# Message scatters behind all gathers and puts, and a last stage that waits for its own scatters alone

## What was changed

The summed messages stay in SBUF (`x_src`, free by then). Scatters of the first 8 edge groups are issued one at a time, after every fourth put; those of the other 25 follow the last put. The last stage waits for the puts and then, node group by node group, until the count of landed scatters has reached a number worked out from `dst` early in the kernel (each edge group whose least `dst` lies below the node group's end counts). `c2` is added to Y on VectorE, in the dense stages and the edge stage, and `c1` is corrected for it once. VectorE scales the fourth columns of the first 84 node groups, GpSimd those of the other 14. Buffers move to make room, and the loops of the last stage are unrolled.

```diff
+    EARLY_A2 = 8
+    HELPED = 84
-        to_a0, to_a1, to_y, to_a2 = (sb(n, [P, T], I32) for n in ("to_a0", "to_a1", "to_y", "to_a2"))
+        to_a0, to_a1, to_y = (sb(n, [P, T], I32) for n in ("to_a0", "to_a1", "to_y"))
+        to_a2 = dst_i
-        four = [part(x_src, 4 * D * n, (4, D)) for n in range(RO)]
+        four = [part(x_dst, 4 * D * n, (4, D)) for n in range(RO)]
 # SyncE
             def store_y(g):
-                wait(sp, aN, g.k + 1)
+                wait(sp, dC, g.k + 1)
...
             for n in range(R):
                 sp.wait_ge(y_put[n], moved(1, edge(n)))
-                sp.wait_ge(added[n], moved(3, edge(n)))
+            sp.wait_ge(aU, 3 * G)
...
+            def load_a2(g):
+                needed = sp.value_load(need_row[0:1, g.k:g.k + 1], min_val=16 * W, max_val=16 * T)
+                sp.wait_ge(a2_added, needed)
...
             def next_ya(g):
                 wait(sp, oTp, g.k - RO + 1)
                 wait(sp, oR, g.k - RO + 1)
-                load_ya(g)
+                load_y(g)
+                load_a2(g)
 # GpSimd
+            def add_messages(s):
+                sums_ready(2, s)
+                if s.k:
+                    pool.wait_ge(a2_added, 16 * W * s.k)
+                for c in range(W):
+                    pool.indirect_dma_start(out=A2, out_offset=rows_of(to_a2, W * s.k + c), in_=x_src[:, W * s.k + c, :],
+                                            in_offset=None, compute_op=ALU.add).then_inc(a2_added, 16)
             def put_y(b):
-                pool.wait_ge(dNe, b.k + 1)
+                pool.wait_ge(dCe, b.k + 1)
...
             for k in range(G):
                 if 0 < k <= G - R:
                     gather_sums(edge(k + R - 1))
                 put_y(edge(k))
-                sums_ready(2, edge(k))
-                add_rows(2, edge(k), to_a2)
+                if k and k % (G // EARLY_A2) == 0:
+                    add_messages(edge(k // (G // EARLY_A2) - 1))
+            for k in range((G - 1) // (G // EARLY_A2), G):
+                add_messages(edge(k))
-            steps(step3, pool, RO, NG, LAGD)
+            for k in range(HELPED, NG):
+                scale_last(last(k))
 # ScalarE
             def copy_sums(ph, s):
                 wait(act, pU, seq(ph, s) + 1)
+                if ph == 2:
+                    nc.scalar.activation(x_src[:, W * s.k:W * (s.k + 1), :].rearrange("p c d -> p (c d)"), bU[:, 0:W * D],
+                                         ACT.Copy).then_inc(aU, 1)
+                    return
 # VectorE
+            def add_c2(g):
+                p, j = dims(g)
+                wait(dve, aN, g.k + 1)
+                v.tensor_tensor(yd[g.slot][0:p, 0:j, :], yd[g.slot][0:p, 0:j, :],
+                                c2_row[0:p, :].unsqueeze(1).broadcast_to([p, j, D]), ALU.add).then_inc(dC, 1)
+            def add_c2e(b):
+                wait(dve, dNe, b.k + 1)
+                wait(dve, y_put[b.slot], moved(0, b))
+                v.tensor_tensor(yc[b.slot][:, :, :], ye[b.k % 2][:, :, :],
+                                c2_row[:, :].unsqueeze(1).broadcast_to([P, W, D]), ALU.add).then_inc(dCe, 1)
+            def scale_4th(g):
+                if g.k >= HELPED:
+                    return
+                p, j = dims(g)
+                wait(dve, oNm, g.k + 1)
+                v.tensor_scalar(yd[g.slot][0:p, j - 1, :], yd[g.slot][0:p, j - 1, :], rs[g.slot][0:p, j - 1:j],
+                                nm[g.slot][0:p, j - 1:j], ALU.mult, ALU.add).then_inc(oNd, 1)
```

More of the change, by code:

```diff
@@ L124, in gnn @@
     Y = nc.dram_tensor("table_y", (NT, D), F32).ap()
+    NEED = nc.dram_tensor("a2_adds_needed", (P,), I32).ap()
     SRCROWS = nc.dram_tensor("src_as_float", (T, P), F32).ap()
@@ L171, in gnn @@
         wo_sb = sb("wos", [P, 2, D])
-        b1_col, b2_col, c1_col, eps_col, eps1_col, ln_col = (sb(n, [P, 1]) for n in ("b1c", "b2c", "c1c", "epc", "ep1", "lnc"))
+        b1_col, b2_col, c1_col, c2_col, c2v, c1n_col, eps_col, eps1_col, ln_col = (sb(n, [P, 1]) for n in (
+            "b1c", "b2c", "c1c", "c2c", "c2v", "c1n", "epc", "ep1", "lnc"))
         b1_row, bo_row, c2_row = (sb(n, [P, D]) for n in ("b1r", "bor", "c2r"))
@@ L197, in gnn @@
         a0_dst = ring("a0_dst", [P, W, U])
-        sums_src = [part(x_dst, W * D * (3 * R + 4 + W) + 2 * W * U * n, (W, 2 * U)) for n in range(R)]
+        sums_src = [part(x_dst, W * D * (3 * R + 5) + 2 * W * U * n, (W, 2 * U)) for n in range(R)]
         ea = [part(x_dst, W * D * n, (W, D)) for n in range(R)]
-        ye = [part(x_dst, W * D * (R + n), (W, D)) for n in range(R)]
+        yc = [part(x_dst, W * D * (R + n), (W, D)) for n in range(R)]
+        ye = [part(x_dst, W * D * (3 * R + 3 + n), (W, D)) for n in range(2)]
         x1Te = [part(x_dst, W * D * (2 * R + n), (1, W * P)).rearrange("p a b -> p (a b)") for n in range(R)]
@@ L204, in gnn @@
         pre = sb("pre", [P, W, D])
-        s1, s2, re, xbe = (part(x_dst, W * D * (3 * R + n), (W, D)) for n in range(4))
+        s1, s2, re = (part(x_dst, W * D * (3 * R + n), (W, D)) for n in range(3))
+        xbe = a0_dst[W]
         count, masked, row1 = (sb(n, [P, W]) for n in ("count", "masked", "row1"))
         junk = {0: [V[c][:, :, :].rearrange("p c d -> p (c d)") for c in range(W)],
-                2: [part(x_dst, W * D * (3 * R + 4 + c), (1, W * P)).rearrange("p a b -> p (a b)") for c in range(W)]}
+                2: [a0_dst[c][:, :, :].rearrange("p c u -> p (c u)")[:, 0:W * P] for c in range(W)]}
         deg, inv = (ring(n, [P, W, 1]) for n in ("deg", "inv"))
@@ L214, in gnn @@
         yd = ring("yd", [P, 4, D], slots=RD)
-        four = [part(x_src, 4 * D * n, (4, D)) for n in range(RO)]
+        four = [part(x_dst, 4 * D * n, (4, D)) for n in range(RO)]
+        dst_groups, bounds_f, reached = S[0][0:G, 0, :], S[1][0:G, 0, 0:P], S[2][0:G, 0, 0:P]
+        bounds_i = sb("bounds_i", [G, P], I32)
+        weight_i, weight = sb("weight_i", [G, 1], I32), sb("weight", [G, 1])
+        least, need_f, need_i = sb("least", [G, 1]), sb("need_f", [P, 1]), sb("need_i", [P, 1], I32)
+        need_row = bounds_i[0:1, :]
         xT, x2T = (sb(n, [P, 4 * P]) for n in ("xT", "x2T"))
@@ L228, in gnn @@
         xs_got = sems("xs_got")
+        a2_added, need_out, need_in, groups_in_sb, bounds_ok, dLeast, dReach, pReach, dNeed, dBound = (sem(n) for n in (
+            "a2_added", "need_out", "need_in", "groups_in_sb", "bounds_ok", "dLeast", "dReach", "pReach", "dNeed", "dBound"))
+        dC, dCe, pC2, dC2, oNd = (sem(n) for n in ("dC", "dCe", "pC2", "dC2", "oNd"))
         w_in, idx_in, rows_out, fill_a, fill_a2 = (
@@ L243, in gnn @@
             "dRse", "dNe", "dM"))
-        (oH, oTp, oTc, oM1, oR1, oM2, oB, oR, oSt, oMv, oSd, oRs, oNm, oN, oNp) = (sem(n) for n in (
-            "oH", "oTp", "oTc", "oM1", "oR1", "oM2", "oB", "oR", "oSt", "oMv", "oSd", "oRs", "oNm", "oN", "oNp"))
+        (oH, oTp, oTc, oM1, oR1, oM2, oR, oSt, oMv, oSd, oRs, oNm, oN, oNp) = (sem(n) for n in (
+            "oH", "oTp", "oTc", "oM1", "oR1", "oM2", "oR", "oSt", "oMv", "oSd", "oRs", "oNm", "oN", "oNp"))
         waited = sem("waited")
-        W_LOADS = 12
+        W_LOADS = 13
         block = ctx.enter_context(nc.Block())
@@ L303, in _ @@
                                  (c1_col[:, :], c1.rearrange("(p o) -> p o", o=1)),
+                                 (c2_col[:, :], c2.rearrange("(p o) -> p o", o=1)),
                                  (b1_row[:, :], b1.partition_broadcast(P)),
@@ L354, in _ @@
                 load_rb(0, edge(k))
+            sp.dma_start(dst_groups[:, :], rb_dst).then_inc(groups_in_sb, 16)
             for n in range(4, CHUNKS):
@@ L390, in _ @@
                     step(edge(k))
+                if ph == 0:
+                    sp.wait_ge(dNeed, 1)
+                    sp.dma_start(NEED.rearrange("(p o) -> p o", o=1), need_i[:, :]).then_inc(need_out, 16)
+                    sp.wait_ge(need_out, 16)
+                    sp.dma_start(need_row, NEED.rearrange("(o p) -> o p", o=1)).then_inc(need_in, 16)
             def load_ea(d):
@@ L422, in _, with load_y @@
                 step2(edge(k))
+            sp.wait_ge(need_in, 16)
             for n in range(R):
                 sp.wait_ge(y_put[n], moved(1, edge(n)))
-                sp.wait_ge(added[n], moved(3, edge(n)))
-            def load_ya(g):
+            sp.wait_ge(aU, 3 * G)
+            def load_y(g):
                 if g.is_any(NG - 1):
                     sp.dma_start(xt[g.slot][0:LP, 0:LJ, :], y_last).then_inc(xt_in[g.slot], 16)
+                else:
+                    sp.dma_start(xt[g.slot][:, :, :], y4[g.k]).then_inc(xt_in[g.slot], 16)
+            def load_a2(g):
+                needed = sp.value_load(need_row[0:1, g.k:g.k + 1], min_val=16 * W, max_val=16 * T)
+                sp.wait_ge(a2_added, needed)
+                if g.is_any(NG - 1):
                     sp.dma_start(four[g.slot][0:LP, 0:LJ, :], a2_last).then_inc(xt_in[g.slot], 16)
                 else:
```

(80 more changed lines are left out.)

## The computation

```python
# layer 1: two rounds of mean aggregation over the edges, then
y = _layernorm(x + concat([x1, x2]) @ Wout + bout)
# layer 2
msg = relu(y[src] + edge_attr)
agg = segment_sum(msg, dst, num_segments=50000)
h   = relu(((1 + eps) * y + agg) @ V1 + c1)
out = _layernorm(y + h @ V2 + c2)
```

## The kernel as it stood

| | before |
|---|---|
| median of 3 runs | 1595.96 us |
| profiled execution, its own time / span | 1598.19 / 1596.1 us |
| mean granted TensorE clock (share of full speed) | 0.854 |
| busy, share of span: PE, DVE, ACT, POOL | 70%, 60%, 50%, 75% |
| last scatter of the edge stage ends | 1298.5 us |
| first GpSimd work of the last stage | 1306.7 us |

### Its profile

The page is one execution under the profiler, slowest core; times in us unless marked ns, Lnnn a source line. Parts: engine busy times, 40 slices in busy tenths (PEclk is TensorE's granted clock), DMA queues, the critical chain, the costliest instruction groups (busy, mean ns, idle before and its releaser), DMA issues.

```text
span 1596.1 us, 25876 instructions
## 1 busy us (share of the span) xinstructions
PE 1109.4 (70%) x6916; PEld 891.9 (56%) x6916; DVE 955.1 (60%) x4080; ACT 799.3 (50%) x1834; POOL 1195.0 (75%) x999
## 2 busy tenths in 40 slices
PE   3300799999948988989727455655455639999997
PEld 1200677777736776767625444554444527777775
DVE  2300478778736655566537555555455519999997
ACT  1200476666645665666514222332233318988987
POOL 6777688787876877788866888888888856666665
PEclk8655899999988999999958777777777759999998
DMA  7999777776676787978753334434343247878885
GB/s 289 418 419 421 211 157 152 156 158 149 142 169 172 190 226 180 240 195 212 184 111 83 86 81 87 85 82 88 79 87 75 49 104 263 282 270 279 279 271 202
DMA packets 215886, 294.67 MB, mean 185 GB/s; under 512 B 24378, under 2 KB 140614, under 8 KB 212198
## 3 DMA queue, kind: packets, MB, share of 16 engines
q1 hardware_dynamic: 155590, 233.98, 43.5%
q0 software_dynamic: 60192, 59.46, 22.4%
HBM read 136.40 MB, written 156.94 MB: 184 GB/s over the span
## 4 chain that ended last, share of the span: by engine, by line
POOL 35%; issue 19%; PE 14%; DVE 14%; DMA 7%; another core or an unknown queue 7%; ACT 1%; SPq 1%; DVEq 0%; POOLq 0%; ACTq 0%
POOL sums_a_a L523 13%; POOL sums_a L523 7%; POOL table_y L568 5%; DVE st L805 5%; POOL x_dst L507 4%; DVE yd L796 4%; POOL x_src L491 4%; DMA sums_a_a<-U,to_a 3%; PE bY L1109 3%; PE bU L1131 3%; POOL a_dst L499 3%; DVE mv L814 2%; PE bH L1095 1%; PE bH L1101 1%
## 5 line engine op out<-in xcount | busy, mean ns | idle before, releaser
L523 POOL DMA_INDIRECT sums_a_a<-U,to_a x198 | 326.8, 1651 | 95.0 <-issue 53.1
L618 ACT ACTIVATE yd<-yd,nm,rs 128x128 f32<-128x128 f32 (+1 forms) x684 | 281.9, 481 | 0.0
L523 POOL DMA_INDIRECT sums_a<-U,to_a x99 | 175.3, 1771 | 31.7 <-issue 29.9
L1149 PE MATMUL bE<-ident,x_dst 128*128 128x128 f32 x99 | 28.7, 425 | 206.7 <-DVE x_dst L917 206.7
L805 DVE BATCH_NORM_STATS2 st<-yd 128x6 f32<-128x128 f32 (+1 forms) x782 | 168.5, 278 | 0.1
L1109 PE MATMUL bY<-wos,x1T 128*128 128x128 f32 (+1 forms) x782 | 156.3, 283 | 7.2 <-DVE yd L796 7.2
L588 POOL TENSOR_TENSOR xt<-xt,c2r 128x512 f32<-128x512 f32 x98 | 148.1, 1511 | 13.8 <-PE bT L1248 13.8
L1109 PE MATMUL bY<-wos,x2T 128*128 128x128 f32 (+1 forms) x782 | 156.3, 283 | 0.0
L1131 PEld LDWEIGHTS bU<-V,S 128*128 128x128 f32 x1188 | 144.9, 197 | 17.6 <-ACT V L669 7.3
L1088 PEld LDWEIGHTS bT<-ident,xt 128*128 128x128 f32 x391 | 50.2, 145 | 182.6 <-DMA xt<-in_x 124.9
L1131 PE MATMUL bU<-V,S 128*128 128x128 f32 x1188 | 147.4, 280 | 5.9 <-ACT V L669 5.9
(11 more groups left out here) (106 smaller groups left out, 2997.4 us busy)
## 6 DMA issues: line engine op xcount, KB each, us to landing
sums_a_a<-x_src SPq DMA_DIRECT2D x28, 1848.0 KB, 50.7
xt<-in_x SPq DMA_DIRECT2D x97, 256.0 KB, 3.2
table_y<-yd SPq DMA_DIRECT2D x97, 256.0 KB, 3.5
xt<-table_y SPq DMA_DIRECT2D x97, 256.0 KB, 2.7
x_src<-sums_a SPq DMA_DIRECT2D x97, 256.0 KB, 2.9
out<-yd SPq DMA_DIRECT2D x97, 256.0 KB, 2.2
sums_a<-zeros SPq DMA_DIRECT2D x29, 768.0 KB, 6.4
rb<-src_as_float SPq DMA_DIRECT2D x66, 192.0 KB, 4.4
```

The source lines that it names most:

```text
L523: pool.indirect_dma_start(out=A2 if ph == 2 else C_units, out_offset=rows_of(index, W * s.k + c), in_=UU[s.slot][:, c, 0:D] if ph == 2 els ...
L618: ins = nc.scalar.activation(y[0:p, q, :], y[0:p, q, :], ACT.Identity, scale=rs[g.slot][0:p, q:q + 1], bias=nm[g.slot][0:p, q:q + 1])
```

## Forecast, written ahead of the run

The prediction took GpSimd's queue to bound the edge stage and VectorE the last stage. Its sum was 1596 - 115 (edge stage) + 27 (scalings) + 10 (c2 adds) + 22 (scatter delay) = 1540 us, range 1490 to 1595.

## Timing with the edit

Run time went down by 6.0%.

The changed kernel takes 1502.4 us, the median of 5 runs (1492.37 to 1507.7), against 1595.28 us before, also of 5 runs. The ratio is 0.9396, with a 95% interval of 0.9361 to 0.9431.

What follows compares the result with a forecast made beforehand.

Steps and rivals of the forecast that it cites:

- the main mechanism: Edge stage: GpSimd's queue bounds it; taking the scatters of 25 of 33 edge groups out frees 155 us at most.
- that GpSimd would wait for VectorE and PE in the edge stage: Edge group without scatters: GpSimd 7.9 us, PE 7.8, DVE (VectorE) 7.1 plus 0.55; nearly equal, they wait, so 9 us.
- 115 us of gain in the edge stage: Edge stage: 25 groups at 9 us and 8 at 14, 337 us instead of about 450.
- 27 us for the scalings that VectorE took over: Last stage, bound by VectorE: 84 scalings of 128 columns at 0.28 to 0.35 us each add 27 us.
- 22 us of delay by the scatters: Last stage: late scatters take 9 us a group; node group 20 needs 72 us of them, loads at about 50.
- The feared 14 us a group: Strongest slower case: late scatters share busy DMA engines, 350 us in all, edge gain only 80: about 1615 us; slower 0.12.
- 10 us for adding c2 to the dense groups: Dense stages: 98 VectorE adds of about 0.7 us, where it has idle time; about 10 us shows.

## Afterwards

### Why the prediction was right, and where its terms missed

The prediction was 1540 us within 1490 to 1595, and faster by over 1%. The kernel came in at 1502.4 us, a ratio of 0.9396 (0.9361 to 0.9431). The direction and the main mechanism held. Two terms of the sum were mis-sized, both to the same side, and one step, that GpSimd would wait for VectorE and PE in the edge stage, did not show.

**The main cause.** The prediction said that GpSimd's queue bounds the edge stage, at 14 us for an edge group of which 6.2 are scatters, and that taking 25 of 33 groups' scatters out of it is the gain. That is shown. With the order alone put back (each group's scatters right after its puts), and every other part of the change kept, the kernel took 1590.21 us, ratio 0.9951 (0.9921 to 0.9981), against 0.9396: the order carries 5.5 of the 6.0 per cent. In the profiled executions the stretch from the first gather of the edge stage to the first VectorE work of the last stage went from 478.1 to 343.3 us.

**The overlap is the other half of it.** With the same order, but all scatters landed before the last stage loads anything, the kernel took 1660.74 us in its one run, and VectorE sat 200.5 us in one wait. Moving work behind other work gained nothing until something could run beside it.

**Missed: 115 us of gain in the edge stage, where 134.8 were measured.** The prediction counted 9 us for each of the 25 groups whose scatters leave, because GpSimd, VectorE and PE, by then nearly equal, would wait for each other, and 14 us for the other 8: 337 us in place of about 450. From the first put to the end of the last scatters in the loop the 33 groups took 446.6 us before and 313.3 after. The miss lies at the end of the loop, where nothing is left to gather: the last five groups took 36.7 us and were counted at 55. The other 28 came out as counted, 8.8 us on average without scatters and 13.9 with them. The 9 us came out for another reason than the one given, though, and that is luck: among them GpSimd hardly waited for any engine, and its own gathers grew from a mean of 0.98 to 1.25 us, which is 0.8 us a group on top of the 7.9 that the prediction left to GpSimd. All 21 gathers of over 1.5 us (of 99; the longest before was 1.33) ran beside the VectorE operation that fills S (a TENSOR_SCALAR of 128x384, three a group). No run takes that operation away, so the cause of the longer gathers stays open.

**Missed: 27 us for the scalings that VectorE took over.** Their durations come to 27.2 us (84 at 324 ns), as counted. What the sum put at nothing is that GpSimd's vector work, most of the scalings and all additions of `c2`, left the last stage: the scaled additions of Y and A2 on VectorE, each with two SBUF operands, fell from a mean of 834 to 604 ns, 22.5 us in all. Without any scatter in it the last stage took 286.1 us, not 292.0 plus 27. VectorE, which bounds it, was busy for 266.3 us of it before and for 258.8 with the order alone put back, though it then had the 84 scalings more (durations of neighbouring operations overlap in the trace, so they add up to more than the busy time). That GpSimd's vector work holds up VectorE was shown by itself: one unused GpSimd addition of 128x512 for each node group made the kernel with the order put back 53 us slower (1643.07 against 1590.21), and a VectorE operation of four columns went from 145 to 817 ns. That run hit another operation than the one that the change relieved, so the mechanism is shown and the 22.5 us are read from the two traces.

**Held: 22 us of delay by the scatters.** The late groups of scatters were to take 9 us each and let the last stage wait in its first part. They are 9.7 us apart on average (1171.4 to 1414.0 us for 25 steps), and VectorE waits in the first 90 us above all. That 9 is so near the 9.7 is in part luck. It was made of 6.2 us of issue and 2 to 4 of landing, and measured were 5.4 and 4.4; the landing had been read from a row that mixes gathers with the scatters and counts from the start of an issue. With the last stage reading x in the place of the sums, and waiting for no scatter, the kernel took 1479.53 us, 23 us less than the changed kernel, and the last stage 288.4 instead of 310.6 us. With the late scatters left out as well it took 1478.71 us: the last stage pays for the waits, and its own loads lose little by the DMA engines that they share, although these are 98% busy in the middle of the last stage. Sharing does lengthen the waits: with the last stage held back until all scatters had landed, the late groups were 7.3 us apart. How much of the 22 us that makes was not measured. The feared 14 us a group did not come.

**Held, nearly: 10 us for adding c2 to the dense groups.** The stretch ahead of the edge stage is 10.7 us longer in the two executions compared, and 16 by the average of six profiled executions that are alike up to there and spread over 13 us. Without these additions it is some 9 us shorter than that average; this term cannot be read closer, and the other 7 us stay open.

Together, in the profiled executions: -134.8 + 10.7 + 18.6 = -105.5 us, where the sum had -115 + 10 + 49 = -56; by medians, -93.

### What to carry to other kernels

A queue that issues in order and bounds its stage is best relieved of the work that nothing nearby waits for, but only if a later stage can run beside that work; the wait then has to be as fine as the data allow, here a count per node group instead of one wait for all, which is worth 158 us (1660.74, one run, against 1502.4). When vector work is moved from GpSimd to VectorE, count both sides: its own duration there, and what VectorE's operations with two SBUF operands get back. A stage relieved of part of its bound can stay bound by the same queue, though another engine is by then as busy: look whether that queue waits at all before counting time for it, and count the last rounds of a loop by themselves where they have less to do.

### What the runs showed of the hardware

- A group of scatters landed 2.0 us after its last issue had ended when the last stage was held back meanwhile (50.1 us in 25 waits), and the groups were 7.3 us apart. Beside the last stage it took 4.35 us on average (108.7 us in 25 waits), 4.3 to 5.4 us while the DMA engines were 98% busy (1260 to 1370 us), and in that stretch the groups were 9.7 to 10.8 us apart. The timeline of GpSimd in the changed kernel shows the wait as the idle time in brackets; the 2.05 us are those of the first late group, ahead of most loads of the last stage. The last line is the sum of these waits (us, times):

```profile
1181.38 1.55 POOL L572 DMA_INDIRECT sums_a<-x_src,dst_i  x1 [4.64 <-DMA sums_a<-x_src,dst_i]
...
1188.70 1.55 POOL L572 DMA_INDIRECT sums_a<-x_src,dst_i  x1 [2.05 <-DMA sums_a<-x_src,dst_i]
...
1342.48 1.55 POOL L572 DMA_INDIRECT sums_a<-x_src,dst_i  x1 [5.21 <-DMA sums_a<-x_src,dst_i]
...
1352.96 1.55 POOL L572 DMA_INDIRECT sums_a<-x_src,dst_i  x1 [5.22 <-DMA sums_a<-x_src,dst_i]
...
  DMA sums_a<-x_src,dst_i: 108.7, 25
```

- A GpSimd addition of 1.28 us held up a VectorE operation of 0.145 us until it ended. The small operation pays the whole rest of the large one, so the loss has nothing to do with its own size.
- TensorE's granted clock in the edge stage was 0.73 of full speed before (870 to 1298 us) and 0.87 after (880 to 1170 us), both mixes of its two levels, 1.2 and 2.4 GHz; PE was busy 230 of 428 us there and then 202 of 290.
